# Moving the graph-convolution weights and bias from one DMA queue to another

### What does this kernel compute?

```python
h = maximum(layernorm(x), 0)
# two graph convolutions
h = relu(einsum('ts,bsh->bth', adj, h @ Wg0 + bg0))
h = relu(einsum('ts,bsh->bth', adj, h @ Wg1 + bg1))
# for p = 1..4: an LSTM of p steps over windows of p rows,
# its last state written back to the last row of each window
for p in range(1, 5):
    h[:, p-1::p] = lstm_last(Wih[p-1], Whh[p-1], bih[p-1], bhh[p-1], windows(h, p))
x = x + h
# attention with 4 heads, masked where adj == 0
h = maximum(layernorm(x), 0)
x = x + attention(h @ W, adj)
```

### What does the change do?

The loads of `gcn` (128 KB) and `bg1_rep` (64 KB) leave SyncE's queue, where they stood ahead of and behind stream 1's rows. They are issued on ScalarE's queue after adj and before its first activation. The semaphores, the waits and all else stay.

```diff
             sp.dma_start(biases[:], lstm_b).then_inc(lstm_b_in, 16)
-            sp.dma_start(gcn[:], gcn_w).then_inc(gcn_w_in, 16)
             for b in range(SB):
                 sp.dma_start(xn[:, 1, batch_tiles(b)], x_nat[:, 1, batch_tiles(b)]).then_inc(x_nat_in[1][b], 16)
-            sp.dma_start(bg1_rep[:], gcn_b).then_inc(gcn_b_in, 16)
             for p in range(SPLIT_P):
                 sp.dma_start(wih[:, p], wih_t[:, p]).then_inc(wih_in[p], 16)
...
         def _(act):
             act.dma_start(adjt[:], adj_t).then_inc(adj_t_in, 16)
+            act.dma_start(gcn[:], gcn_w).then_inc(gcn_w_in, 16)
+            act.dma_start(bg1_rep[:], gcn_b).then_inc(gcn_b_in, 16)
 
             act.wait_ge(warm_ready, 1)
```

### Where does the old version spend its time?

The page is one execution under the profiler, slowest core; times in us unless marked ns, Lnnn a source line. Parts: engine busy times, 40 slices in busy tenths (PEclk is TensorE's granted clock), DMA queues, the critical chain, the costliest instruction groups (busy, mean ns, idle before and its releaser), DMA issues.

```text
span 89.6 us, 2035 instructions; the slowest of 8 cores (88.7 to 89.6 us)
## 1 busy us (share of the span) xinstructions
PE 80.7 (90%) x619; PEld 67.7 (76%) x619; DVE 69.3 (77%) x263; ACT 64.1 (72%) x203; POOL 13.1 (15%) x25
## 2 busy tenths in 40 slices
PE   4988999999999899999999999969985997999950
PEld 1335897977999799999999999959554885865610
DVE  1079991498799867757989976897799998999980
ACT  4108802666999979696779877578299999999910
POOL 3026484920000000000050100050200000000000
PEclk9999999999999999999999999999999999999999
DMA  0898999200000000000000000000000000000042
GB/s 8 170 287 121 296 380 344 86 14 11 0 0 4 0 0 0 7 0 0 0 0 0 0 0 7 4 0 4 0 0 0 7 0 0 0 4 7 0 145 89
DMA packets 2890, 4.47 MB, mean 50 GB/s; under 512 B 448, under 2 KB 1856, under 8 KB 2880
## 3 DMA queue, kind: packets, MB, share of 16 engines
q1 hardware_dynamic: 2736, 4.08, 15.5%
q10 hardware_dynamic: 144, 0.26, 0.8%
HBM read 3.82 MB, written 0.52 MB: 48 GB/s over the span
## 4 chain that ended last, share of the span: by engine, by line
PE 66%; ACT 17%; DVE 5%; DMA 5%; issue 3%; POOL 1%; ACTq 0%; DVEq 0%
PE gate_ps L567 16%; PE gate_ps L602 13%; ACT probs L752 9%; PE gate_ps L564 6%; ACT gate L722 6%; DMA xn<-x_nat 5%; PE work_ps L534 4%; PE gate_ps L658 3%; PE work_ps L515 3%; PE work_ps L678 2%; PE gate_ps L678 2%; PE work_ps L658 2%; PE gate_ps L581 2%; PE gate_ps L626 2%; PE gate_ps L647 1%
## 5 line engine op out<-in xcount | busy, mean ns | idle before, releaser
L722 ACT ACTIVATE gate<-gate_ps,gate_bias 128x128 f32<-128x128 f32 (+2 forms) x78 | 26.4, 411 | 4.4 <-PE gate_ps L602 2.8
L752 ACT ACTIVATE probs<-probs,neg_max 128x256 f32<-128x256 f32 x32 | 15.8, 510 | 1.7 <-DVE neg_max L940 1.7
L567 PE MATMUL gate_ps<-h_t,wih 128*128 128x128 f32 (+1 forms) x104 | 16.8, 296 | 0.0
L567 PEld LDWEIGHTS gate_ps<-h_t,wih 128*128 128x128 f32 x104 | 14.4, 189 | 0.6 <-issue 0.2
L602 PE MATMUL gate_ps<-h_step,whh 128*128 128x128 f32 (+1 forms) x80 | 12.6, 291 | 0.0
L729 ACT ACTIVATE tanh_c<-cell 128x256 f32<-128x256 f32 (+2 forms) x22 | 7.9, 359 | 4.7 <-DVE cell L862 2.6
L602 PEld LDWEIGHTS gate_ps<-h_step,whh 128*128 128x128 f32 x80 | 10.9, 190 | 0.2
L463 POOL TENSOR_TENSOR rstd<-veps,minus_half 128x1 f32<-128x1 f32 (+1 forms) x6 | 3.5, 599 | 41.9 <-DVE veps L915 41.9
L752 ACT ACTIVATION_READ_ACCUMULATOR probs<-probs,neg_max 128x1 f32 x32 | 6.5, 203 | 0.0
L857 DVE SCALAR_TENSOR_TENSOR cell<-gate 128x256 f32<-128x256 f32 (+2 forms) x10 | 4.4, 442 | 2.6 <-ACT gate L722 2.4
L940 DVE CUSTOM_DVE_ANT_0 probs<-work_ps,mask 128x256 f32<-128x256 f32 x16 | 5.9, 418 | 0.5 <-PE work_ps L647 0.5
(11 more groups left out here) (145 smaller groups left out, 189.1 us busy)
## 6 DMA issues: line engine op xcount, KB each, us to landing
xn<-x_nat SPq DMA_DIRECT2D x4, 128.0 KB, 4.4
wih<-wih_t SPq DMA_DIRECT2D x2, 256.0 KB, 7.9
wih<-wih_t SPq DMA_DIRECT2D x1, 512.0 KB, 10.2
whh<-whh_t SPq DMA_DIRECT2D x1, 512.0 KB, 11.0
xt<-x_t SPq DMA_DIRECT2D x1, 512.0 KB, 10.7
out<-y_t SPq DMA_DIRECT2D x4, 128.0 KB, 2.0
adjt<-adj_t ACTq DMA_DIRECT2D x1, 256.0 KB, 4.5
whh<-whh_t SPq DMA_DIRECT2D x1, 256.0 KB, 9.4
```

What stands on the lines that cost most here:

```text
L567: last = mm(gate_ps[s][:, part, at:at + n], wih[:, p - 1, g, :], window(s, i), start=first, stop=FIRST[i], skip_group_check=True)
L722: nc.scalar.activation(gate[:, s, i % 2, g, 0:n], gate_ps[s][:, part, at:at + n], ACT.Tanh, bias=gate_bias[:, p - 1, g:g + 1], scale=(1.0 ...
L752: last = nc.scalar.activation(probs[:, s, stage[2], qt, :], probs[:, s, stage[2], qt, :], ACT.Exp, scale=-1.0, bias=neg_max[:, s, b, qt, h ...
```

### What were the times without the change?

| | |
|---|---|
| median of 3 runs | 91.08 us (90.98 to 92.11) |
| the profiled execution, its own time | 91.38 us |
| its span, slowest core | 89.6 us (cores 88.7 to 89.6) |
| granted TensorE clock by core | 0.992 to 1.0 |
| PE busy | 80.7 us, 90% |
| VectorE busy | 69.3 us, 77% |
| ScalarE busy | 64.1 us, 72% |
| GpSimd busy | 13.1 us, 15% |
| 16 DMA engines busy, in slices of 2.24 us from 0 us on | 0, 8, 9, 8, 9, 9, 9, 2 tenths |

### Faster or slower?

The edit cost 1.4% of the run time.

The kernel became slower: 92.90 us median of 4 runs (92.17 to 93.33). The kernel before, run beside it, had 91.59 us (90.98 to 92.11, 4 runs), and the ratio is 1.0145 with a 95% interval of 1.0085 to 1.0205. The forecast was 90.8 us. In some executions of most kernels here, the one before too, a core comes late or a die runs at a lower clock; all ratios leave the clearly slower executions out, and so can differ a little from the quotient of two medians.

A forecast was written before the change was run, and what follows sets the result against it. The first 20 us were taken as paced by x's first rows (4.30 us transfer), then TensorE from 7.65 us. Less GpSimd stretching, partly made good already, takes off 0.2 to 0.5 us: 91.08 becomes 90.8 us, range 90.2 to 91.5.

The forecast's parts named there:

- The weights and the bias are waited for by nobody: Loading phase: weights issued at 2.10 us are read at 8.40 us, the bias at 11.01 us; sooner landing buys nothing itself.
- The second stream's rows come sooner, worth nothing: SyncE's queue: these rows are issued 0.43 us earlier, worth nothing since VectorE does its statistics without waiting for them.
- the table load moves at no cost: ScalarE: the 1.28 us table load moves about 0.9 us, ending near 3.3 us; free, as next work is at 6.90 us.
- A cell update stretched by GpSimd's last split shrinks: GpSimd's LSTM weight splits: weights land 0.3 to 0.8 us sooner, removing 0.3 to 0.6 us of the 1.06 us update's stretching.
- The unlikely case: Loading phase: weights right behind adj take engine time from x's first rows, which land 0.6 us later; time 91.7 us.

### Why was the prediction wrong?

The main cause of the loss: the graph-convolution weights and the bias, 192 KB, were issued on ScalarE's queue right behind adj, at 1.16 and 1.64 us, so that they were in flight together with the first rows of x and adj. The rows or adj then landed up to 1.2 us later on some of the eight cores, and the chip's time is that of the latest core. On the slowest core rows took 6.0 us from issue to landing (median of four loads) and adj 6.0 us, against 4.4 and 4.5 us on the slowest core before, and the bias was added at 13.33 us in place of 11.01 us.

Three comparisons show it. With SyncE's issue times kept by two loads of 512 bytes and the 192 KB still issued on ScalarE's queue at 1.22 and 1.64 us, the kernel stayed slower (ratio 1.0058, 1.0012 to 1.0103), and the latest core got to its second batch at 6.89 us. With one wait added, so that ScalarE issued them only after the first rows had landed, it was 6.14 us, against 6.32 us in the kernel before. In all eight profiles of kernels with loads right behind adj the latest core got there at 6.89 to 7.88 us. And with these loads all on SyncE's queue, in a changed order, the ratio was 0.9977 (0.9946 to 1.0007).

Point by point:

- **The weights and the bias are waited for by nobody, so getting them sooner buys nothing.** Right. In the change TensorE reached the weights at 10.75 us for lateness of its own.
- **The second stream's rows come sooner, worth nothing; the table load moves at no cost.** The table load ended at 3.41 us, and ScalarE's first normalisation was at 8.05 us: right. For the rows the prediction said that VectorE never waits for the second stream's. That holds on the slowest core, but three other cores waited 0.19 to 0.90 us for them before the change. That sooner rows don't pay was right where all these loads stood in one queue (0.9977). Whether they cost in the change is open. With both loads behind ScalarE's first activation, leaving SyncE's freed slots empty gave 1.0225 (1.0146 to 1.0304), and filling them with 512-byte loads gave 1.0058 (1.0012 to 1.0103). This points to a cost of the earlier issues on SyncE's queue, but it was measured on two chips. Holding the LSTM weights back until rows and adj had landed left 1.0135 (1.0058 to 1.0212), so the loss doesn't need them.
- **A cell update stretched by GpSimd's last split shrinks: 0.3 to 0.6 us.** Borne out in mechanism and size. It took 0.43 us on the slowest core, where that of before had 1.06 us, and from the bias to the end 78.1 us, not 78.6 us. When a second copy of the two loads was added on ScalarE's queue, the stretch was there on two cores with late splits (1.37 and 1.52 us), and the same part of the work took 78.95 and 79.01 us.
- **The unlikely case: the weights behind adj take engine time from the first rows, 0.6 us, 91.7 us.** This named the cause, but the forecast of 90.8 us counted nothing for it, and its range ended at 91.5 us, below the price of this case. The step that failed is this one: the landing of the first rows and of adj was taken as unchanged in the sum. The latest first statistics moved by 1.2 us (5.05 to 6.22 us), adj came at 6.73 us, and the time grew by 1.3 us. The 0.6 us was too small because what counts is the latest of eight cores, over two batches of rows and adj. In four runs of a kernel that differs from the change only in a table load one microsecond earlier, the mean span of all cores rose by 1.1 us (88.95 to 90.04 us) and that of the slowest by 2.0 us (89.3 to 91.3 us).
- **What was not foreseen at all:** late adj leaves TensorE idle. On core 5 it waited 1.24 us, and its next matmuls took about twice as long. Core 0 had its first rows as late as core 5 (6.22 and 6.19 us) but no slow matmuls, and added the bias at 12.20 us, not 13.33 us. By this comparison, of the 2.3 us that the slowest core lost about 1.1 us are the slow matmuls and 1.2 us the late rows. It isn't needed for the loss: with four more warm-up matmuls no core had slow ones, and the ratio was 1.0141 (1.0074 to 1.0208).

The Trainium skill, "DMA: Bandwidth & Descriptors", section "Issuing engines are not separate DMA queues", says that transfers started by different engines run on the same 16 DMA engines and interleave, and that starting them on several engines saves only the sequencer's time. The traces agree: SyncE's two issues of 0.43 us each were saved, and the rows of SyncE's queue came later.

Three things stay open. The first is whether the second queue or the earlier start does the harm. The two loads changed both at once (issued at 2.10 and 3.52 us before, at 1.16 and 1.64 us in the change), and no run put them on ScalarE's queue at their old times, or early on SyncE's. The second is why one core is hit and its neighbour not. In the profile of the change cores 0 and 1 start their statistics at 6.22 and 4.01 us, and where cores 6 and 7 start at 5.08 and 4.20 us, core 6 waits another 1.16 us. The Trainium skill, "HBM Reference", section "Specifications (TRN2)", says that two cores of a pair share a memory domain's bandwidth. That would fit, but no run here had one core of a pair idle, so it wasn't tested. The third is the share of SyncE's earlier issues: the ratios of the two kernels with filled slots (1.0058, 1.0086) have intervals that reach into that of the change.

### What carries over to other kernels?

When the first inputs of a kernel are still in flight, a load that isn't urgent is safest behind them in their own queue. Started early on a second queue it wasn't free here, because it was in flight with what was urgent. Held back too long it wasn't free either: issued at 4.87 us, the weights landed so late that TensorE waited 5.70 us for them on one core. A kernel whose time is that of the slowest of eight cores should be judged by the latest landing over all cores, not by that of one. If the work behind a landmark takes the same time on all cores (78.0 to 78.2 us here), compare when each core reaches the landmark: the lost time lies ahead of it. And an experiment that moves an issue has to be checked in the timeline: two runs here meant to issue loads later and did not.

### What did the hardware show unexpectedly?

- Landing times of like transfers differ widely between cores in one execution: first rows of 128 KB, issued at the same time on all cores, were used from 4.01 to 6.22 us on. Moving 192 KB to another queue and to an earlier issue, with the total unchanged, widened this from 1.1 to 2.2 us.
- A load that stands behind ScalarE's first activation in the program doesn't wait for it: on all eight cores it was issued at 1.22 to 1.23 us, while the table load of that activation ran from about 1.16 to 2.44 us. A wait on a semaphore did hold it back, to 4.87 us on core 5.
- TensorE's matmuls ran at about half speed after a short idling, with a granted clock of 1.00 (2.4 GHz) in the rows. Windows of core 5, then of core 0 (stretch in us, its length, busy us of PE, PEld, DVE, ACT and POOL, granted clock, DMA share, GB/s), and timelines of both:

```profile
6.00:8.00 2.00, 1.13 (x3) 0.99 (x4) 1.71 (x10) 0.00 (x0) 0.75 (x2) 1.00 1.07 171
...
6.00:8.00 2.00, 1.32 (x5) 0.77 (x5) 1.68 (x9) 0.00 (x0) 0.72 (x2) 1.00 0.81 148
```

```profile
6.87 2.05 PE L489 MATMUL work_ps<-adjt,ones 128*128 128x256 f32 x4 [1.24 <-DMA adjt<-adj_t]
...
8.71 0.63 PE L506 MATMUL gate_ps<-warm 128*128 128x512 bf16 x1
...
6.64 1.10 PE L489 MATMUL work_ps<-adjt,ones 128*128 128x256 f32 x4 [1.02 <-DMA adjt<-adj_t]
7.58 0.38 PE L506 MATMUL gate_ps<-warm 128*128 128x512 bf16 x1
```

  Core 5 idled 1.24 us and then took 2.05 us for four matmuls and 0.63 us for a warm-up one; core 0 idled 1.02 us and took 1.10 and 0.38 us. Durations near twice as long fit the lower level, 1.2 GHz, though the granted clock of these rows doesn't show it; that the clock is the reason is inferred from the durations alone.
- A 128 KB load issued at 4.87 us on the second queue, behind LSTM weights on the first, took 9.4 us to land; issued on the second queue at 1.16 us it took 6.3 us, and at 2.10 us on SyncE's queue, in the kernel before, 4.5 us.
